# A DLRM cross network on one core: other source layout of the first weights, other places for three kinds of side work

**Profile.** One profiled execution on the slowest core, in us unless ns is written; L12 is line 12 of the kernel. 1 busy time (PEld: TensorE's weight loads), 2 busy tenths in 40 slices (PEclk: granted clock), 3 DMA queues, 4 the chain that ended last, 5 costly groups with the idle time before them and its releaser, 6 DMA issues.

```text
span 1307.4 us, 22666 instructions
## 1 busy us (share of the span) xinstructions
PE 1261.9 (97%) x5999; PEld 1027.1 (79%) x5999; DVE 1154.5 (88%) x3681; ACT 783.5 (60%) x2415; POOL 966.8 (74%) x965
## 2 busy tenths in 40 slices
PE   3899999999999999999999999999999999999998
PEld 3666777788878888788887888878887888878886
DVE  6899999999899988899889998899989998899970
ACT  1445546675566755667556765667556675666543
POOL 7888678888788787877888787886888765555640
PEclk8899999999999999999999999999999999999999
DMA  6521325213121231203222132211312123120201
GB/s 189 141 60 38 77 71 137 53 26 91 50 61 38 57 81 43 58 25 85 55 58 53 25 89 54 61 45 36 90 41 60 37 61 75 39 57 22 35 1 17
DMA packets 105218, 78.28 MB, mean 60 GB/s; under 512 B 52358, under 2 KB 77904, under 8 KB 104980
## 3 DMA queue, kind: packets, MB, share of 16 engines
q1 hardware_dynamic: 94122, 73.52, 22.1%
q0 software_dynamic: 9408, 2.43, 2.1%
q10 hardware_dynamic: 1560, 0.90, 0.2%
HBM read 16.24 MB, written 4.94 MB: 16 GB/s over the span
## 4 chain that ended last, share of the span: by engine, by line
PE 90%; DVE 3%; POOL 2%; DMA 2%; issue 1%; ACT 1%; SPq 1%; POOLq 0%; DVEq 0%
PE u_ps L664 62%; PE x_ps L639 10%; PE post_ps L693 5%; PE post_ps L684 5%; PE post_ps L703 2%; PE x_ps L632 2%; DVE parts L1043 2%; PE post_ps L711 1%; PE post_ps L582 1%; POOL parts L394 1%; DMA w_rows<-L_rec_f 1%; POOL xg L516 1%; DMA p<-L_rec_f 1%; PE u_ps L684 1%; DVE x_rot L917 1%
## 5 line engine op out<-in xcount | busy, mean ns | idle before, releaser
L1043 DVE SCALAR_TENSOR_TENSOR parts<-u_ps,xp,parts 128x128 f32<-128x128 f32 x2864 | 793.6, 342 | 80.9 <-PE u_ps L664 73.7
L878 ACT ACTIVATE parts<-u_ps,xp 128x128 f32<-128x128 f32 x1872 | 537.9, 372 | 416.0 <-PE u_ps L664 403.7
L394 POOL TENSOR_TENSOR parts<-parts 128x1024 f32<-128x1024 f32 (+1 forms) x508 | 607.5, 1196 | 205.7 <-ACT parts L878 112.2
L664 PE MATMUL u_ps<-w_hi,x_hi 128*128 128x512 f32 (+1 forms) x1280 | 565.8, 442 | 2.2 <-DVE x_lo L927 1.1
L664 PE MATMUL u_ps<-w_hi,x_lo 128*128 128x512 f32 (+1 forms) x1280 | 497.0, 388 | 0.0
L664 PE MATMUL u_ps<-w_lo,x_hi 128*128 128x512 f32 (+1 forms) x1280 | 495.5, 387 | 0.0
L516 POOL DMA_INDIRECT xg<-tbl,ids_all x294 | 283.2, 963 | 84.1 <-issue 61.0
L664 PEld LDWEIGHTS u_ps<-w_hi,x_hi 128*128 128x128 f32 x1280 | 242.0, 189 | 59.5 <-DVE parts L1043 12.5
L664 PEld LDWEIGHTS u_ps<-w_hi,x_lo 128*128 128x128 f32 x1280 | 240.5, 188 | 49.5
L664 PEld LDWEIGHTS u_ps<-w_lo,x_hi 128*128 128x128 f32 x1280 | 242.6, 190 | 46.4 <-issue 6.7
L803 ACT ACTIVATE z_hi<-z_ps 117x512 fp32r<-117x512 f32 (+1 forms) x189 | 114.1, 604 | 40.8 <-DVE z_ps L917 39.3
(11 more groups left out here) (108 smaller groups left out, 669.7 us busy)
## 6 DMA issues: line engine op xcount, KB each, us to landing
x_rot<-xt SPq DMA_DIRECT2D x620, 78.0 KB
x2r<-x SPq DMA_DIRECT2D x256, 32.0 KB
xg<-tbl,ids_all POOLq DMA_INDIRECT x294
x_rows<-xp SPq DMA_DIRECT2D x8, 320.0 KB, 4.0
blk<-x_rows SPq DMA_DIRECT2D x128, 20.0 KB
wt_sb<-W_top SPq DMA_DIRECT2D x1, 768.0 KB
w_cols<-L_rec_f SPq DMA_DIRECT2D x1, 760.5 KB
w_rows<-L_rec_f SPq DMA_DIRECT2D x1, 760.5 KB
```

Of the source, the lines that this page charges most:

```text
L394: eng.tensor_tensor(s[:, to:to + count], s[:, to:to + count], s[:, of:of + count], ALU.add).then_inc(add_step, 1)
L664: last = pe.matmul(out, x1[:, q % 2, r * P:(r + 1) * P], w[:, cols], start=(k == 0), stop=(k == 2))
L878: act.activation(parts[:, i % 2, features_of(True, j, u) + k, :], u_ps[s % RING][:, k * M:(k + 1) * M], ACT.Copy, scale=xp[:, j % 2, i, f: ...
L1043: dve.scalar_tensor_tensor(acc, prod, x0, acc, ALU.mult, ALU.add).then_inc(dve_part, 1)
```

**Old kernel.**

| what | value |
|---|---|
| time, median of 3 runs (lowest to highest) | 1309.65 us (1309.47 to 1310.14) |
| the profiled execution's own time, its span | 1309.23 us, 1307.4 us |
| PE, DVE, ACT, POOL busy, share of the span | 97%, 88%, 60%, 74% |
| PE busy in 20 to 30, 30 to 40, 40 to 50, 50 to 60 us | 3.56, 4.62, 9.12, 9.58 us of 10 |
| granted clock in the same stretches | 0.73, 0.50, 0.92, 1.00 |
| DVE busy, 80 to 100, 100 to 150, 250 to 1280 us | 19.34 of 20, 46.08 of 50, 931.59 of 1030 us |
| first matmul of the second layer starts at | 50.18 us |

**Task.**

```python
e = stack([tbl_f[ids[:, f]] for f in range(39)], axis=1)      # (1024, 39, 16)
x0, xk, outs = e, e, []
for W in (f0, f1, f2):            # (39*39, 128), (128*39, 128), (128*39, 128)
    z = einsum('bfd,bgd->bfgd', x0, xk).reshape(b, f * g, d)
    xk = einsum('bpd,pm->bmd', z, W)
    outs.append(xk)
z = concatenate(outs, axis=1).sum(-1)                         # (1024, 384)
h = relu(concatenate([z, dense_ctx], 1) @ W_top1 + b_top1)    # 400 -> 512
h = relu(h @ W_top2 + b_top2)                                 # 512 -> 256
y = h @ W_top3
```

**Change tried.** It touches five places. Only the rotated rows of features 13 to 38 are now read from copies in DRAM (26 rows of 45 and 52 rows of 26, in place of 39 rows of 58 and 58 rows of 39); those of features 0 to 12 are read from f0 itself, so `v_in` counts twelve transfers, not six. The loads of the small tables are shared nine to nine between the SP and ACT queues (six and twelve before). The second half of the second layer's weights no longer waits until the rows of group 0 are gathered; the loads of the dense network's weights do. On DVE the sum of the first weights comes ahead of the last of the six picks, and the low parts of the second layer's weights stand at other places among the first products; the sum over a whole quad stands directly behind `x1_low` in place of two slots later. GpSimd issues 15 gathers of group 1 before the first tile's sum, not 18, and the rest over seven tiles, not six.

```diff
...
 COLS = TQ * P
 ROT = F // 2 + 1
 RPC = 3
+WRAP = F // 3
 CHUNKS = -(-ROT // RPC)
 FPB = 4
 BANKS = -(-F // FPB)
...
 W1_PARTS = (range(0, 5), range(5, 10))
+LOW_AT = {0: range(0, 3), 2: (3, 4), 3: (5,), 4: (6,), 5: (7,), 6: (8, 9)}
 XR_ACT, XR_DVE = (2, 4, 6), (0, 1, 3, 5)
 FX = F + 1
...
 ZERO_SLOT = (52, 62, 72, 82)
 GATHER_TILES = GATHER_LAST + TILES - GATHER_FROM
-THIRD_LAST, THIRD_PER_TILE = 8, 2
+EARLY_TILES = TILES - GATHER_FROM
+SECOND, THIRD = (15, 15, 19, 22, 26, 29, 33, 36, 39), (12, 16, 19, 23, 26, 29, 33, 36, 39)
 def rows_of(c):
...
         onehot_t = onehot_t[0:SMALL_ROWS]
-        w0_cols = nc.dram_tensor("w0_cols", (F, F + ROT - 1, M), FP32).ap()
-        w0_rows = nc.dram_tensor("w0_rows", ((F + ROT - 1) * F, M), FP32).ap()
+        w0_cols = nc.dram_tensor("w0_cols", (F - WRAP, F - WRAP + ROT - 1, M), FP32).ap()
+        w0_rows = nc.dram_tensor("w0_rows", (2 * (F - WRAP), F - WRAP, M), FP32).ap()
         x0_rows = nc.dram_tensor("x0_rows", (P, D, FX), FP32).ap()
         u_ps = [pb(f"u_ps{i}", [P, FPB * M]) for i in range(RING)]
...
             sp.dma_start(ids_all[:, 0, :], ids[0:P, :]).then_inc(ids0_in, 16)
             sp.dma_start(ident[:], c_ident).then_inc(ident_in, 16)
-            load_small(sp, range(0, n_small, 3))
-            src = w0.rearrange("(f g) m -> f g m", g=F)
-            sp.dma_start(w0_cols[:, 0:F, :], src).then_inc(w0_in, 16)
-            sp.dma_start(w0_cols[:, F:F + ROT - 1, :], src[:, 0:ROT - 1, :]).then_inc(w0_in, 16)
-            for first, n in ((0, F), (F, ROT - 1)):
-                sp.dma_start(w0_rows[F * first:F * (first + n), :].rearrange("(p r) m -> p (r m)", p=F),
-                             w0[0:F * n, :].rearrange("(p r) m -> p (r m)", p=F)).then_inc(w0_in, 16)
-            sp.wait_ge(w0_in, 16 * 4)
-            for flat, row, step, dst in ((w0_cols.rearrange("f g m -> (f g) m"), F + ROT, 1, va), (w0_rows, F + 1, F, vb)):
+            load_small(sp, range(0, n_small, 2))
+            def rotated(flat, first, features, row, step, dst):
                 for r in range(RPC):
                     n = len(range(r, ROT, RPC))
                     rows = bass.AP(tensor=flat.tensor, offset=flat.offset + r * step * M,
-                                   ap=[[row * M, F], [RPC * step * M, n], [1, M]])
-                    sp.dma_start(dst[F * r:F * (r + 1), 0:n, :], rows).then_inc(v_in, 16)
+                                   ap=[[row * M, features], [RPC * step * M, n], [1, M]])
+                    sp.dma_start(dst[F * r + first:F * r + first + features, 0:n, :], rows).then_inc(v_in, 16)
+            src, n = w0.rearrange("(f g) m -> f g m", g=F), F - WRAP
+            sp.dma_start(w0_cols[:, 0:n, :], src[WRAP:F, WRAP:F, :]).then_inc(w0_in, 16)
+            sp.dma_start(w0_cols[:, n:n + ROT - 1, :], src[WRAP:F, 0:ROT - 1, :]).then_inc(w0_in, 16)
+            sp.dma_start(w0_rows[0:n, :, :], src[WRAP:F, WRAP:F, :]).then_inc(w0_in, 16)
+            sp.dma_start(w0_rows[n:2 * n, :, :], src[0:n, WRAP:F, :]).then_inc(w0_in, 16)
+            rotated(w0, 0, WRAP, F + 1, 1, va)
+            rotated(w0, 0, WRAP, F + 1, F, vb)
+            sp.wait_ge(w0_in, 16 * 4)
+            rotated(w0_cols.rearrange("f g m -> (f g) m"), WRAP, n, n + ROT, 1, va)
+            rotated(w0_rows.rearrange("f g m -> (f g) m"), WRAP, n, n + 1, n, vb)
             sp.dma_start(ids_all[:, 1:GROUPS, :], ids[P:B, :].rearrange("(j p) f -> p j f", p=P)).then_inc(ids_in, 16)
             for k, banks in enumerate(W1_PARTS):
-                if k:
-                    x0_is_gathered(sp, 0)
                 fs = slice(FPB * banks[0], min(F, FPB * (banks[-1] + 1)))
                 sp.dma_start(w1_stage[:, fs.start * M:fs.stop * M],
                              w1[fs.start * M:fs.stop * M, :].rearrange("(f g) m -> g f m", g=M)).then_inc(w1_in[k], 16)
+            x0_is_gathered(sp, 0)
             sp.wait_ge(zeroed, 3)
             sp.dma_start(wt1_sb[:, 0:3, :], wt1[0:3 * P, :].rearrange("(k p) n -> p k n", p=P)).then_inc(mlp_in, 16)
             sp.dma_start(wt1_sb[0:DENSE, 3, :], wt1[3 * P:3 * P + DENSE, :]).then_inc(mlp_in, 16)
...
             def spread(g, n):
-                early = TILES - GATHER_FROM
-                if g == 1 and n > early:
-                    first = spread(1, early)
-                    return first - (first - F) * (n - early - 1) // (GATHER_LAST - 1)
-                if g == 2:
-                    first = THIRD_PER_TILE * early
-                    return THIRD_PER_TILE * n if n <= early else first - (first - F) * (n - early) // THIRD_LAST
+                if g == 1 or g == 2:
+                    done = SECOND if g == 1 else THIRD
+                    return done[0] * n // EARLY_TILES if n <= EARLY_TILES else done[n - EARLY_TILES]
                 return min(F, -(-F * n // GATHER_TILES))
...
             pool.wait_ge(v_prep, CHUNKS + 2)
             for j in range(GROUPS):
                 for i in range(TILES):
-                    if i < (THIRD_LAST if j == 1 else GATHER_LAST) and j + 1 < GROUPS:
+                    if i < (len(SECOND) - 1 if j < 2 else GATHER_LAST) and j + 1 < GROUPS:
                         n = i + TILES - GATHER_FROM
                         gathers(j + 1, spread(j + 1, n), spread(j + 1, n + 1))
                     if i >= GATHER_FROM and j + 2 < GROUPS:
...
         @block.scalar
         def _(act):
-            load_small(act, [i for i in range(n_small) if i % 3])
+            load_small(act, range(1, n_small, 2))
             def permute(g, q):
...
                     dve.tensor_tensor(x_rot[0:rows, c, :] if is_whole(n) else z_ps[0:rows, :],
                                       a_ps[0:rows, :], x_rot[0:rows, c, :], ALU.mult).then_inc(z_ready, 1)
                 if due(j, s, X1L_AT):
-                    x1_low(due(j, s, X1L_AT)[0])
-                if due(j, s, S0_AT):
+                    n = due(j, s, X1L_AT)[0]
+                    x1_low(n)
+                    if is_whole(n):
+                        sum_x1(n)
+                if due(j, s, S0_AT) and not is_whole(due(j, s, S0_AT)[0]):
                     sum_x1(due(j, s, S0_AT)[0])
             def x1_low(n):
...
                     dve.wait_ge(w1_hi_ready, u + 1)
                     dve.tensor_tensor(w1_lo[:, cols], w1_stage[:, cols], w1_hi[:, cols].bitcast(FP32), ALU.subtract).then_inc(w1_lo_ready, 1)
+            def first_weights():
+                dve.wait_ge(v_in, 16 * 4 * RPC)
+                for c in range(CHUNKS):
+                    dve.tensor_tensor(vs[0:rows_of(c), c, :], va[0:rows_of(c), c, :], vb[0:rows_of(c), c, :], ALU.add).then_inc(v_prep, 1)
+                dve.wait_ge(v_prep, CHUNKS)
+                dve.tensor_scalar(vs[0:F, 0, :], vs[0:F, 0, :], 0.5, None, ALU.mult).then_inc(v_prep, 1)
+                dve.wait_ge(v_prep, CHUNKS + 1)
+                dve.nop().then_inc(v_prep, 1)
+            def first_weights_low():
+                dve.wait_ge(v_hi_ready, 1)
+                for c in range(CHUNKS):
+                    last = dve.tensor_tensor(v_lo[0:rows_of(c), c, :], vs[0:rows_of(c), c, :],
+                                             v_hi[0:rows_of(c), c, :].bitcast(FP32), ALU.subtract)
+                last.then_inc(v_lo_ready, 1)
             for n in range(PICKS):
                 pick_rows(n)
-            dve.wait_ge(v_in, 16 * 2 * RPC)
-            for c in range(CHUNKS):
-                dve.tensor_tensor(vs[0:rows_of(c), c, :], va[0:rows_of(c), c, :], vb[0:rows_of(c), c, :], ALU.add).then_inc(v_prep, 1)
-            dve.wait_ge(v_prep, CHUNKS)
-            dve.tensor_scalar(vs[0:F, 0, :], vs[0:F, 0, :], 0.5, None, ALU.mult).then_inc(v_prep, 1)
-            dve.wait_ge(v_prep, CHUNKS + 1)
-            dve.nop().then_inc(v_prep, 1)
-            dve.wait_ge(v_hi_ready, 1)
-            for c in range(CHUNKS):
-                last = dve.tensor_tensor(v_lo[0:rows_of(c), c, :], vs[0:rows_of(c), c, :],
-                                         v_hi[0:rows_of(c), c, :].bitcast(FP32), ALU.subtract)
-            last.then_inc(v_lo_ready, 1)
-            w1_low(W1_PARTS[0])
+                if n == PICKS - 2:
+                    first_weights()
+            first_weights_low()
+            w1_low(LOW_AT[0])
             dve.wait_ge(xp_ready, 1)
             for c in XR_DVE[:2]:
                 rotate_x0(dve.tensor_copy, c).then_inc(xr_dve, 1)
...
                 if c < len(XR_DVE) - 2:
                     rotate_x0(dve.tensor_copy, XR_DVE[c + 2]).then_inc(xr_dve, 1)
                 first_product(c)
-                if c == 2:
-                    w1_low(W1_PARTS[1][:2])
-            w1_low(W1_PARTS[1][2:])
+                if c > 0 and c in LOW_AT:
+                    w1_low(LOW_AT[c])
             x1_low(0)
             sum_x1(0)
             for j in range(GROUPS):
```

**Forecast.** After its start the kernel was taken as bound by TensorE, 97% busy. Start 1.3, sums 3.5, fourth stop and clock 2 and gathers 1 sum to 7.8 us, so 1301.8 us, range 1297.5 to 1306.5 for 8 in 10.

**Outcome.** About level: a run takes 0.30% less time than it did.

The changed kernel takes 1305.51 us (1304.84 to 1306.42, ten runs); the kernel before took 1309.39 us (1308.47 to 1310.71, ten runs) beside it. The ratio is 0.9970 with a 95% interval of 0.9961 to 0.9980: 3.9 us faster, half of the 7.8 us forecast, and inside the range, 1.0 us from its upper end.

A forecast was written before the change was run, and what follows sets the result against it.

The forecast's parts named there:

- Start: Ahead of the first slot (50.2 us): high parts of the second weights done before 33 us, whole chain 1.3 us sooner.
- strongest way to slower: Second weights' second half beside last gathers: rows 4 us later, VectorE bounds group 0; about 1312.5 us; slower by over 0.2%: 0.04.
- Sums: Group 0: TensorE's three 1.6 us waits for a quad's sum nearly go with sums two slots sooner; 3.5 of 4.9 us.
- the fourth stop and its lower clock: Just before 195 us: a stop of about 1.6 us, then 18 matmuls in 5.42, not 3.96 us; 2 of 3 us counted.
- Gathers: Three fewer ahead of the first sum: GpSimd 3.7 us sooner, most of VectorE's 1.9 us wait gone; 1 us counted.

**Why the prediction was half right: the sooner sums gained half of what was forecast, and the start came later, not sooner.**

The measured gain of 3.9 us (1309.39 to 1305.51) comes mainly from the quad sums done two slots sooner: with them alone put back the changed kernel took 1308.21 us, 2.7 us more, and no run of the one reaches those of the other (1307.33 to 1308.85 against 1304.84 to 1306.42). The rest of the gain was partly given back by a later start.

- **Start, forecast 1.3 us sooner: this step failed.** It assumed that the weight loads go out sooner, that the gathered rows still come at 33.05 us, and that ScalarE's high parts of the second weights, done before 33 us, then no longer stand ahead of the permutation. The loads went out at 23.39 us, against 23.14, as nine small loads now stand ahead of the copies. Nor had the load been the main thing that the high parts waited for: in the kernel before it held them for 0.28 us, behind the high parts of the first weights; in the kernel after it held them for 2.48 us, and they were done at 34.03 us, not before 33. And the second half of the second weights flew beside the last gathers: rows at 36.4 us, first slot 1.7 us later. With only that load held back again, the rows came at 33.26 us and the time was 1304.17 us, 1.3 us less; with only that load let go in the kernel before, the rows came 4 us later. Against the forecast the first slot is 3.0 us off, but in time this is the smaller part of the missing 3.9 us, as the 1.3 us show. The prediction had named this load as its strongest way to slower, and the rows did come 3.4 us late. These rows, 3.4 and 4 us late beside the load, agree with the Trainium skill, DMA: Bandwidth & Descriptors, Queues, rings and completion order, that each DMA engine takes turns, packet by packet, between the queues that have work.
- **Sums, forecast 3.5 us, and 2 us more for the fourth stop and its lower clock: right in kind, twice too large, and the larger part of the missing 3.9 us.** All four stops are gone, 6.5 us in all, but putting them back cost 2.7 us, since VectorE is busy 20.00 of 20 and 48.51 of 50 us between 80 and 150 us and TensorE now waits 2.7 us for its products instead. The lower clock (granted 0.83 between 190 and 200 us) behind the fourth stop didn't return with the stop: with the sums put back it was 1.00 there, and so it was in the kernel before with only the second half's load let go, which has all four stops. So the clock's part of the 2 us (5.42 in place of 3.96 us for 18 matmuls) rested on one execution.
- **Gathers, forecast 1 us: not clear of the noise.** 18 gathers put back cost 0.6 us, a difference smaller than the runs' spread.
- **Not forecast: VectorE's new order.** Added to the kernel before with only the sooner sums and the 15 gathers, it took the time from 1305.95 to 1304.62 us; the runs of the two overlap. The old order lets VectorE's subtractions of two SBUF operands meet GpSimd's copies: a copy of 0.97 us took 4.7 us in one trace, seven subtractions of 1.50 us took 3.44 us in another. This is in line with the Trainium skill, SBUF — State Buffer, Who interferes with whom: VectorE and GpSimd share a pair of SBUF ports, and one locks the other out. That the 1.3 us come by this is not shown: with the new order added alone, three subtractions still met the copies, and no trace of a median execution of the old order is at hand.
- The parts fit together. Put back one at a time, sums and gathers cost 2.7 and 0.6 us; put into the kernel before by themselves, the two gained 3.5 us (1309.48 to 1305.95). From there the new order of loads and low parts, with the load held, gained 1.8 us (1305.95 to 1304.17), and letting the load go cost 1.3: 4.0 us, measured 3.9. Of these steps only the sums are well clear of the runs' spread. For the smaller copies in DRAM 0.5 us are left (1304.62 to 1304.17), within the spread.

**What to carry to other kernels.**

A load moved forward is not free if it flies beside the transfer that the chain waits for: look at what is in flight when the awaited transfer lands, and at the queue's own order, before counting on "sooner". Price a stop of the busiest engine by what the next engine can take up, not by its length: four stops of 1.6 us were worth 2.7 us beside a VectorE that was busy throughout. Judge a later start together with what paces the stage behind it: in the kernel before, letting the load go moved the first slot 3 us back and showed no cost, while with sums, gathers and VectorE's order changed, 2.75 us in the traces went with 1.3 us in the medians. That GpSimd's gathers hid the late start in the first case is likely by its trace, but the two costs are too near each other for the spread to show the difference.

**What the runs showed of the hardware that was not expected.**

- The second half of the second weights in flight, beside the first, made the last gather's rows land 4.5 to 5.6 us after the last issue ended, in place of 1.4 to 2.6 us with the second half held back.
- Which of VectorE and GpSimd is held when they meet on SBUF differs between executions of nearly the same program: GpSimd's copy (4.7 us in place of 0.97) in one, VectorE's subtractions (3.44 us in place of 1.50) in the other. In both the engine that had begun first went on: the subtractions at 32.90 us, ahead of the copies at 33.05, and the copies at 33.44, ahead of the subtractions at 33.90. In a third, with subtractions from 33.54 us and copies from 33.78, both took longer (3.46 us in place of 1.90 for three subtractions, 4.05 in place of 2.98 for three copies).
- The kernels differ in spread: 4.7 us over eight runs for the kernel before with the sooner sums and 15 gathers, 1.6 us over ten for the changed kernel, whose subtractions end over 2 us ahead of the rows. That the meeting makes the spread is not shown: in the trace of the kernel before with the load let go subtractions and copies don't meet, and its runs range over 4.2 us; with sums, gathers and VectorE's new order alone they meet, and five runs range over 1.4 us.
- The same stop of 1.6 us ahead of the split quads was followed by a granted clock of 0.83 (mean of the 10 us from 190 to 200 us; 0.50 from 196 to 198 us) in one trace and of 1.00 in two others.
